# Routing weights of 32 experts: spread over the partitions by DMA and weighed in by GpSimd

## What was changed

The weights are no longer split, and `p_route` with its matmuls is gone. The turned weights (32 experts by 512 tokens, f32) are written to DRAM, and 16 DMAs a batch read them back, each with two experts' rows repeated over the 128 partitions, even partitions for one expert and odd ones for the other ("in turns"); the rows of gate and up and the columns of down are packed in the same order. Eight DMAs count on one semaphore, and a turn whose n is 0 or 8 waits for its eight. GpSimd multiplies the silu of gate by the weights, ahead of VectorE's one multiplication with up. Gate, up and the products have three buffers each instead of two or three. Input turn and router come one turn later (n = 4 and 5), turning and copying the weights one turn sooner (n = 11), and the rest of the routing moves with them.

```diff
-    wp = sb("route_parts", [P, TJ, PARTS, EX], BF16)
-    wT = sb("route_parts_T", [NTE, 2, T], BF16)
-
-    RS, RHID = 2, 3
-    sg = sb("gated", [P, RS, T])
-    hid = sb("hidden", [P, RHID, T])
+    wT = sb("route_w_T", [EX, 2, T])
+    w_rep = sb("route_rep", [P, 2, ET, T])
+
+
+
+    R = 3
+    HALF = ET // 2
+    sg = sb("gated", [P, R, T])
+    hid = sb("hidden", [P, R, T])
     dT = sb("mixed_T", [P, T])
     fo = sb("mixed", [P, TJ, D])
 
-    p_g = [pb(f"p_gate{k}", [P, T]) for k in range(2)]
-    p_u = [pb(f"p_up{k}", [P, T]) for k in range(2)]
-    p_w = [pb(f"p_route{k}", [P, T]) for k in range(2)]
+    p_g = [pb(f"p_gate{k}", [P, T]) for k in range(R)]
+    p_u = [pb(f"p_up{k}", [P, T]) for k in range(R)]
...
+    def before(signal, s, n):
+
+        return signal.at(s, n + 1 - R) if n >= R else signal.at(s - 1, min(MT, MT - R + 1 + (n + 1) % R))
+
     @block.sync
     def _(sp):
-        for s in range(NB):
+        prime(sp, "sync")
+
+        def save_weights(s, b):
+            sp.wait_ge(w_copied.sem, w_copied.at(s))
+            for k in range(2):
+                sp.wait_ge(w_here[k].sem, w_here[k].at(s - 2))
+            sp.dma_start(route_scratch[b], wT[:, b, :]).then_inc(w_saved.sem, 16)
+
+        def spread_weights(s, b, n):
+
+            if n == 0:
+                sp.wait_ge(w_saved.sem, w_saved.at(s))
+                sp.wait_ge(weighted.sem, weighted.at(s - 2))
+            rows = route_scratch[b, PAIR * n:PAIR * (n + 1), :].unsqueeze(0).broadcast_to([EH, PAIR, T])
+            sp.dma_start(w_rep[:, b, n, :], rows).then_inc(w_here[n // HALF].sem, 16)
+
+        def store(s):
             sp.wait_ge(added.sem, added.at(s))
             sp.dma_start(out[s].rearrange("(j p) d -> p j d", p=P),
                          xr[:, TJ * (s + FRONT):TJ * (s + FRONT + 1), :]).then_inc(stored, 16)
+
+        for s in range(NB):
+            save_weights(s, s % 2)
+            for n in range(ET):
+                spread_weights(s, s % 2, n)
+            if s >= 2:
+                store(s - 2)
+        for s in range(NB - 2, NB):
+            store(s)
+        for k in range(2):
+            sp.wait_ge(w_here[k].sem, w_here[k].at(NB - 1))
+        sp.wait_ge(w_saved.sem, w_saved.at(NB - 1))
...
-                last = nc.tensor.matmul(p_m[0:NTE, j * P:(j + 1) * P],
-                                        wp[:, j, :, :].rearrange("p k e -> p (k e)"), ident_b[:, :],
-                                        start=True, stop=True)
+                last = nc.tensor.transpose(p_m[0:EX, j * P:(j + 1) * P], wt[:, j, :], ident)
             last.then_inc(w_turned.sem, 1)
 
         def gate_up(s, b, n):
-            k = (n + b) % 2
-            pe.wait_ge(gated.sem, gated.at(s, n - 1))
-            nc.tensor.matmul(p_g[k][:, :], W("gate", MT, P)[:, n, :], xT[:, b, :], start=True, stop=True)\
+            pe.wait_ge(gated.sem, before(gated, s, n))
+            nc.tensor.matmul(p_g[n % R][:, :], W("gate", MT, P)[:, n, :], xT[:, b, :], start=True, stop=True)\
                 .then_inc(gate_ready.sem, 1)
-            pe.wait_ge(upped.sem, upped.at(s, n - 1))
-            nc.tensor.matmul(p_u[k][:, :], W("up", MT, P)[:, n, :], xT[:, b, :], start=True, stop=True)\
+            pe.wait_ge(upped.sem, before(upped, s, n))
+            nc.tensor.matmul(p_u[n % R][:, :], W("up", MT, P)[:, n, :], xT[:, b, :], start=True, stop=True)\
                 .then_inc(up_ready.sem, 1)
-
-        def spread_w(s, b, n):
-
-            if n == 0:
-                pe.wait_ge(w_copied.sem, w_copied.at(s))
-            pe.wait_ge(weighted.sem, weighted.at(s, n - 1))
-            nc.tensor.matmul(p_w[n % 2][:, :], pick[:, n, :], wT[:, b, :], start=True, stop=True)\
-                .then_inc(w_ready.sem, 1)
 
         def down(s, n):
             if n == 0:
                 pe.wait_ge(d_read.sem, d_read.at(s - 1))
-            if n < ET:
-                pe.wait_ge(weighted.sem, weighted.at(s, n + 1))
-            else:
-                pe.wait_ge(upped.sem, upped.at(s))
-            nc.tensor.matmul(p_d[:, :], W("down", MT, D)[:, n, :], hid[:, n % RHID, :],
+            pe.wait_ge(upped.sem, upped.at(s, n + 1))
+            nc.tensor.matmul(p_d[:, :], W("down", MT, D)[:, n, :], hid[:, n % R, :],
                              start=(n == 0), stop=(n == MT - 1)).then_inc(down_done.sem, 1)
...
         def prepare(s, b, n):
-            if n == 3:
+            if n == 4:
                 x_turn(s)
-            if n == 4:
+            if n == 5:
                 route(s, b)
-            if n == 12:
+            if n == 11:
                 w_turn(s)
 
         def finish(s, n, last_step=False):
             if n < 2:
                 down(s, MT - 2 + n)
-            if n == 5:
+            if n == 6:
                 turn_mixed(s, last_step)
 
         for n in range(MT):
...
-            act.wait_ge(w_ready.sem, w_ready.at(s - 2))
-            nc.scalar.activation(wT[:, b, :], p_m[0:NTE, :], ACT.Copy).then_inc(w_copied.sem, 1)
-
-        def silu(s, b, n):
-            k = (n + b) % 2
+            act.wait_ge(w_saved.sem, w_saved.at(s - 2))
+            nc.scalar.activation(wT[:, b, :], p_m[0:EX, :], ACT.Copy).then_inc(w_copied.sem, 1)
+
+        def silu(s, n):
             act.wait_ge(gate_ready.sem, gate_ready.at(s, n + 1))
-            act.wait_ge(upped.sem, upped.at(s, n - 1))
-            nc.scalar.activation(sg[:, k, :], p_g[k][:, :], ACT.Silu).then_inc(gated.sem, 1)
...
-        def split(s):
-
-            for k in range(PARTS):
-                dve.wait_ge(split_done.sem, split_done.at(s, 2 * k))
-                if k == 0:
-                    dve.wait_ge(routed.sem, routed.at(s, 22))
-                    dve.wait_ge(w_turned.sem, w_turned.at(s - 1))
-                if k == PARTS - 1:
-                    nc.vector.tensor_copy(wp[:, :, k, :], wt[:, :, :]).then_inc(routed.sem, 1)
-                    continue
-                nc.vector.tensor_copy(wp[:, :, k, :], wt[:, :, :]).then_inc(split_done.sem, 1)
-                dve.wait_ge(split_done.sem, split_done.at(s, 2 * k + 1))
-                nc.vector.tensor_tensor(wt[:, :, :], wt[:, :, :], wp[:, :, k, :], ALU.subtract)\
-                    .then_inc(split_done.sem, 1)
-
-        def multiply_up(s, b, n):
-            k = (n + b) % 2
+        def multiply_up(s, n):
             dve.wait_ge(up_ready.sem, up_ready.at(s, n + 1))
-            dve.wait_ge(gated.sem, gated.at(s, n + 1))
-
-            dve.wait_ge(down_done.sem, down_done.at(s, n - 2) if n >= RHID else
-                        down_done.at(s - 1, MT - 1 if n == 0 else MT))
-            nc.vector.tensor_tensor(hid[:, n % RHID, :], p_u[k][:, :], sg[:, k, :], ALU.mult)\
+            if n < ET:
+                dve.wait_ge(weighted.sem, weighted.at(s, n + 1))
+            else:
+                dve.wait_ge(gated.sem, gated.at(s))
+
+            dve.wait_ge(down_done.sem, before(down_done, s, n))
+            nc.vector.tensor_tensor(hid[:, n % R, :], p_u[n % R][:, :], sg[:, n % R, :], ALU.mult)\
                 .then_inc(upped.sem, 1)
-
-        def weigh(s, n):
-            dve.wait_ge(upped.sem, upped.at(s, n + 1))
-            dve.wait_ge(w_ready.sem, w_ready.at(s, n + 1))
-            nc.vector.tensor_tensor(hid[:, n % RHID, :], hid[:, n % RHID, :], p_w[n % 2][:, :], ALU.mult)\
-                .then_inc(weighted.sem, 1)
...
-            if n == 5:
+            if n == 6:
                 group_scores(s)
-            if n == 6:
+            if n == 7:
                 group_ranks(s)
             if n == 7:
                 kth_best(s)
@@ -2384,8 +2377,6 @@
                 choose(s)
             if n == 9:
                 weights(s)
-            if n == 10:
-                split(s)
...
+        def weigh(s, b, n):
+            pool.wait_ge(gated.sem, gated.at(s, n + 1))
+            if n % HALF == 0:
+                pool.wait_ge(w_here[n // HALF].sem, w_here[n // HALF].at(s))
+            nc.gpsimd.tensor_tensor(sg[:, n % R, :], sg[:, n % R, :], w_rep[:, b, n, :], ALU.mult)\
+                .then_inc(weighted.sem, 1)
+
         rstd(0, 0, x_stats, x_rstd)
-        with pool.Fori(0, NB) as s:
-            rstd(s + 1, 0, x_stats, x_rstd)
-            rstd(s - 1, 1, fo_stats, fo_rstd)
+        with pool.Fori(0, NB // 2) as m:
+            for b in range(2):
+                s = 2 * m + b
+                for n in range(MT):
+                    if n < ET:
+                        weigh(s, b, n)
+                    if n == 0:
+                        rstd(s + 1, 0, x_stats, x_rstd)
+                    if n == 11:
+                        rstd(s - 1, 1, fo_stats, fo_rstd)
...
+    in_turns = lambda a: a.reshape(ET, PAIR, EH, D).transpose(0, 2, 1, 3).reshape(EX * EH, D)
+    gate = np.concatenate([in_turns(i["L1_ffn_gate_w"]), shared(i["L1_ffn_shared_gate_w"])])
+    up = np.concatenate([in_turns(i["L1_ffn_up_w"]), shared(i["L1_ffn_shared_up_w"])])
```

(65 more changed lines are left out.)

## The computation

```python
h = layer_norm(x)                                   # 512 tokens x 128, of each batch
scores = sigmoid(h @ router.T)                      # 32 experts, in 4 groups of 8
allowed = the two groups with the best sum of two   # else 0
top4 = top_k(allowed, 4)
w = scores[top4] / (sum(scores[top4]) + 1e-20) * 2.5
y = sum over e of w[e] * ((silu(h @ gate[e].T) * (h @ up[e].T)) @ down[e].T)   # width 64, w = 0 outside the top 4
y = y + the shared expert (width 128, no weight)
x = x + layer_norm(y)
```

## Where the time went without the edit

| | |
|---|---|
| median of three runs | 4318.41 us |
| the profiled execution, its time | 4326.03 us |
| its span in the profile | 4324.2 us |
| busy over the span: TensorE | 3649.6 us (84%) |
| VectorE | 3497.0 us (81%) |
| ScalarE | 2354.3 us (54%) |
| GpSimd | 2100.7 us (49%) |
| DMA over the span | 201.83 MB |
| the stretch of the experts | from about 3505 us to the end |
| busy from 3800 to 3900 us | TensorE 100.00 us, VectorE 70.40, ScalarE 32.41, GpSimd 5.06 |

### Its profile

One profiled execution on the slowest core, in us unless ns is written; L12 is line 12 of the kernel. 1 busy time (PEld: TensorE's weight loads), 2 busy tenths in 40 slices (PEclk: granted clock), 3 DMA queues, 4 the chain that ended last, 5 costly groups with the idle time before them and its releaser, 6 DMA issues. The chain is left out here.

```text
span 4324.2 us, 52828 instructions
## 1 busy us (share of the span) xinstructions
PE 3649.6 (84%) x12614; PEld 1302.3 (30%) x12710; DVE 3497.0 (81%) x5399; ACT 2354.3 (54%) x3591; POOL 2100.7 (49%) x1358
## 2 busy tenths in 40 slices
PE   4878878788787887878875799999999969999999
PEld 1222222222122222222222233333333324444444
DVE  3999999999999999998971688888888856767766
ACT  3666566665666656666552266666666623333332
POOL 3887788877888778887771122222212210000000
PEclk7989989899898998989897599899899979999999
DMA  4111111111111111111111111111111100000000
GB/s 137 53 37 64 59 65 54 37 62 59 65 56 38 59 59 65 59 39 55 59 59 47 59 60 50 40 60 53 38 60 58 42 19 5 5 5 5 5 8 8
DMA packets 109163, 201.83 MB, mean 47 GB/s; under 512 B 12206, under 2 KB 35646, under 8 KB 108510
## 3 DMA queue, kind: packets, MB, share of 16 engines
q1 hardware_dynamic: 108894, 199.49, 14.1%
HBM read 161.22 MB, written 37.29 MB: 46 GB/s over the span
## 5 line engine op out<-in xcount | busy, mean ns | idle before, releaser
L1009 POOL TENSOR_TENSOR state<-state,c_rep 128x1024 f32<-128x1024 f32 x512 | 1203.2, 2359 | 384.0 <-DVE state L854 381.9
L854 DVE TENSOR_TENSOR_SCAN state<-decay,p_drive 128x1024 f32<-128x1024 f32 x512 | 1170.7, 2287 | 57.1 <-DVE p_drive L846 17.7
L1692 DVE TENSOR_REDUCE row_max<-p_scores 128x1 f32<-128x512 f32 x1088 | 686.6, 682 | 164.1 <-PE p_scores L1438 162.0
L1586 ACT ACTIVATE probs_T<-p_scores_T 128x512 f32<-128x512 f32 x1024 | 564.0, 597 | 347.5 <-PE p_scores_T L1456 342.8
L687 ACT ACTIVATE decay<-dt_rep,a_neg 128x511 f32<-128x511 f32 x1030 | 673.4, 711 | 99.2 <-DVE state L854 95.6
L846 DVE TENSOR_TENSOR p_drive<-dtu_rep,p_b 128x1024 f32<-128x1024 f32 x512 | 627.1, 1225 | 64.3 <-DMA dtu_rep<-dt_scratch 20.6
L450 PE MATMUL p_y<-state,w 128*32 128x512 f32 x2064 | 606.5, 670 | 30.2 <-DVE p_drive L846 15.9
L1438 PE MATMUL p_scores<-k_stack,q_stack 72*128 72x512 bf16 x1088 | 452.3, 428 | 32.9 <-DMA q_stack<-q_k_scratch 19.8
L1456 PE MATMUL p_scores_T<-q_stack,k_stack 75*128 75x512 bf16 x1024 | 414.2, 414 | 60.3 <-DMA q_stack<-minus_max_parts 48.3
L439 PE MATMUL p_b<-b_parts,pick_b 128*128 128x512 bf16 x418 | 176.5, 423 | 305.4 <-DVE p_drive L846 304.2
L706 ACT ACTIVATE ffn_raw<-p_ffn,w 128x512 f32<-128x512 f32 x208 | 142.3, 684 | 492.5 <-PE p_ffn L510 248.6
(11 more groups left out here) (231 smaller groups left out, 4888.3 us busy)
## 6 DMA issues: line engine op xcount, KB each, us to landing
c_rep<-c_scratch SPq DMA_DIRECT2D x136, 256.0 KB, 3.0
dt_rep<-dt_scratch SPq DMA_DIRECT2D x132, 256.0 KB, 3.2
dtu_rep<-dt_scratch SPq DMA_DIRECT2D x132, 256.0 KB, 3.0
k_stack<-q_k_scratch SPq DMA_DIRECT2D x216, 96.0 KB
q_stack<-q_k_scratch SPq DMA_DIRECT2D x216, 96.0 KB
dt_scratch<-dt_dtu SPq DMA_DIRECT2D x34, 512.0 KB, 3.4
q_k_scratch<-q_k_parts SPq DMA_DIRECT2D x36, 384.0 KB, 2.8
w<-w_in SPq DMA_DIRECT2D x1, 4456.0 KB, 13.9
```

The costliest lines, as they stand in the source:

```text
L854: nc.vector.tensor_tensor_scan(flat(pair(hs, j)), flat(pair(dA, j)), flat(p_dr[:, :, :]), 0.0, ALU.mult, ALU.add).then_inc(scanned.sem, 1)
L1009: nc.gpsimd.tensor_tensor(pair(hs, j), pair(hs, j), crep[:, j % NG0, :].unsqueeze(1).broadcast_to([P, 2, T]), ALU.mult)\
L1586: nc.scalar.activation(pt[:, i % RP, :], p_st[i % 2][:, :], ACT.Exp).then_inc(exped.sem, 1)
L1692: nc.vector.tensor_reduce(mx[:, j, h:h + 1], p_s[i % 3][:, :], AX.X, ALU.max).then_inc(maxed.sem, 1)
```

## On the chip

Change in run time: +0.33%.

| | before | after |
|---|---|---|
| median of 20 runs each | 4316.14 us (4303.23 to 4333.66) | 4333.79 us (4315.41 to 4353.52) |
| ratio to before | | 1.0033, 95% interval 1.002 to 1.0045 |
| the profiled execution, its time | 4326.03 us | 4315.41 us |
| its span | 4324.2 us | 4312.5 us |
| from the first router matmul of the experts to the end | 4324.2 - 3508.91 = 815.3 us | 4312.5 - 3481.02 = 831.5 us |

The two profiled executions stand the other way round than the medians: the one of after was the fastest of its 20, and its earlier stages, which the change doesn't touch, ended 27.9 us sooner. The stage that was changed is 16.2 us longer, and the medians differ by 17.65 us. (The ratio compares all the runs; the two medians alone give 1.0041.)

A forecast was written before the change was run, and what follows sets the result against it. The prediction took TensorE to bound the experts. From 4318 us it took 53 us off for TensorE's work, added 4 for VectorE's routing and 8 for the first batch's transfers: 4277 us, range 4258 to 4302 us.

The forecast's parts named there:

- TensorE bounds the experts: Experts: TensorE busy all 100 us; removing 16 route matmuls a batch saves 56 us, f32 turning returns 3, net 53 us.
- The product moves to GpSimd: Each expert turn: second multiplication moves from VectorE to GpSimd, 1.18 us inside about 2.6 us, no wait per turn.
- VectorE, freed of one product a turn, should just make the routing: Routing: weights ready two turns after their last step; VectorE should just make it, 0 to 0.5 us a batch, 4 us in all.
- The trip through DRAM is hidden but in the first batch: Weights' write to DRAM and reading back: hidden in steady state; only the first batch pays openly, about 8 us.
- The rival: Weight transfers: 256 KB each follow singly at 3.0 us, some 10 us beyond slack a batch, about 4430 us; slower by over 0.5%: 0.08.

## Afterwards

### Why the prediction was wrong

The forecast was 4277 us; the kernel took 4333.79 us, on the other side of its start. **The main cause of the miss is one cost that the sum lacked: GpSimd's product of each turn holds back VectorE's operations that work on SBUF alone, and through them TensorE.** A batch is the distance of two batches' router matmuls; it was 49.35 us in the kernel before and 50.05 in the changed one. With GpSimd only writing for 1.1 us a turn instead of reading and multiplying for 1.28 us, the batch took 46.57 us and the kernel 4274.36 us; with the same product given to VectorE, 46.46 us and 4282.61 us; with nothing but a useless product on GpSimd added to the kernel before, the batch went from 49.35 to 53.26 us.

Step by step:

- "TensorE bounds the experts; 16 route matmuls of 0.22 us and 0.2 us of turning back make 53 us." Right: with GpSimd's product cut to 32 columns the batch is 46.09 us against 49.35, which is 3.26 us, or 52 us over 16.
- "The product moves to GpSimd, 1.18 us inside a turn of 2.6 us, and I expect no wait per turn." The duration was near (1.28 us), the conclusion was not. This is the step that failed. It judged GpSimd's time and the length of the chain, but not what the two engines do to each other, so the sum has no term for it. Of VectorE's operations in the routing `equal_kth` went from 0.285 to 1.355 us, `over_kth` from 0.292 to 1.351, `allowed` from 0.285 to 1.003, and the four normalizing operations of the output from 0.34 to 0.575 us in the mean (one of the four, beside a product of GpSimd, took 1.29 us, the others 0.34).
- "VectorE, freed of one product a turn, should just make the routing; 0 to 0.5 us a batch." It was freed of 0.69 us a turn and lost it again where it counted. Three of the routing operations alone are 2.9 us longer (1.07 + 1.06 + 0.72), two more (the bias and the group sums) add about 1.1 us, and all five stand in VectorE's order ahead of the product with up of turn 9 (of a batch's 17), with TensorE only two turns behind. That product started 5.45 us after its inputs were there, against 1.67 us with GpSimd only writing and as much with its product cut to 32 columns, and the down matmul behind it waited 1.92 us in every batch; in every other batch one more waited 0.7 to 1.4 us. The turning of the weights, for which this term was meant, added 0.14 us. In 600 us TensorE idled 30 us, and its granted clock was 0.98 instead of 1.00. So the term of 0.25 us a batch, 4 us in all, was in truth 50.05 - 46.1, about 4 us a batch and 63 us over 16, more than all that TensorE gained.
- "The trip through DRAM is hidden but in the first batch, which pays about 8 us." Right in the mechanism: GpSimd waited for a transfer in the first batch, where its first product started 8 us after the silu it reads, and never again, though 16 transfers of 256 KB a batch were issued 0.65 us apart and landed after 4.8 us each. The price was a little lower: TensorE stood still for 4.74 us there, and what the kernel pays once is 5.7 us. The rival, transfers one after another at 3.0 us each and 4430 us in all, did not come about.
- The way to slower was looked for in the transfers. The one that came lay between two engines of which neither was near its limit (VectorE 333.87 us, GpSimd 273.54 us of 600).

How the operations divide can be read from which of them grew among those that began while GpSimd's product ran. The product with up takes one input from PSUM and stayed at 0.69 us; the reduction that fell there, `group_rank`, stayed at 0.22 us, as before; sums, products and comparisons of two SBUF tiles lasted until 0.04 to 0.16 us after the end of GpSimd's product, and went back to 0.29 us when GpSimd only wrote. Those that began before GpSimd's product did not grow. The Trainium skill, "SBUF — State Buffer", section "Who interferes with whom", states this rule: "A DVE instruction with two SBUF inputs contends with a GpSimd instruction that reads SBUF, not with one that only writes it", since the two engines share a pair of ports and one locks the other out for its whole instruction. The traces agree, with 1.355 against 0.285 us for `equal_kth`. The same section counts VectorE's tensor_scalar, in its mode with two ports, among what contends, and there too the traces agree, though they don't show the mode: it grew beside GpSimd's product (0.34 to 0.575 us in the mean) and also beside the pure write (0.52 us).

On the clock the traces show that in 7 batches of the changed kernel the granted clock fell to 0.50, that is 1.2 of 2.4 GHz, for about 3 us, some 1 to 2 us after the down matmul had waited its 1.92 us; a gate's 0.86 us become 1.7 us there, and such a batch is about 1.5 us longer. In the kernels with the cut product, with the pure write and with the product on VectorE, where TensorE idles 0.6 to 7 us of 600, the clock is 1.00. But it is 1.00 also in the kernel before with the useless product, where TensorE idles 31 us of 600. What makes the clock fall in the one and not in the other stays open.

A smaller part of the loss seems not to be contention. The kernel with the writing GpSimd is 0.5 us a batch above the one with the short product. It falls on every second batch (about 47.2 against 45.99 us), the one with a table load ahead of its first silu, where GpSimd waits for the next batch's statistics before it goes on to the second turn. The trace speaks for the length of the chain: in such a batch VectorE stood idle for 2.73 us until GpSimd's write of that turn ended, and the down matmul of that turn then waited 0.92 us. No run tests this by itself.

### What to carry to other kernels

Work moved to an idle GpSimd is not free of VectorE: before the move, list VectorE's operations that read two SBUF tiles or are tensor_scalars, see which of them will fall beside GpSimd's new work, and count each as up to GpSimd's instruction longer (about 1.1 us here). What matters is whether these stand in VectorE's order ahead of something that the bounding engine waits for; a busy share says nothing about it. Here the better half of the change was to take the spreading off TensorE, and it pays (4282.61 us, ratio 0.9911 to the kernel before) once the product stays on VectorE: that engine is then busy for 428 of 600 us instead of 334, and TensorE waits 2 us instead of 30.

### What the runs showed of the hardware that was not expected

- VectorE's 0.29 us operation beside a 1.27 us product of GpSimd takes 1.35 us: it ends about 0.15 us after the other, so the two don't share.
- The one that started first kept its time: VectorE's 0.28 us comparison, begun 0.02 us before GpSimd's product, was not lengthened, and the product took 1.38 us.
- Beside GpSimd products that follow one another the two take turns: of four tensor_scalars of VectorE the first took 0.34 us and the other three 1.32 to 1.46 us each, 4.32 us for the four instead of 1.11 us.
- GpSimd's delay is small in the other direction: its product took 1.26 to 1.38 us throughout in the changed kernel.
- A memset of 128x1024 f32 takes GpSimd 0.95 us, leaves VectorE's products of two SBUF tiles at 0.29 us, and lengthens its tensor_scalars: one of four, the one beside it, took 1.10 us, and the mean went from 0.34 to 0.52 us.
